# Reordering the first attention pass of a hybrid conv, attention and expert kernel: block maxima, first scores, and the second image's values

## The chip, the cores and the metric

The kernel runs on the eight cores of one Trainium2 chip. Each core takes two of the sixteen images and does the whole network for them; nothing passes between cores. The metric is the device time of the slowest core, in microseconds (us). The median of three runs is 649.88 us.

Names of engines: TensorE (PE in the profile) multiplies matrices, VectorE (DVE) reads PSUM and reduces, ScalarE (ACT) evaluates exponentials and copies, GpSimd (POOL) works on SBUF alone, SyncE (SP) issues DMAs. The engines run their own instruction streams strictly in order and meet only at semaphores.

## The reference, cut to what matters

An image is 56 x 56 tokens of 32 channels, 3136 tokens. After group norm, window attention and two token MLPs come two layers, each of them attention and an expert network:

```python
x = x + window_attention(_gn(x))            # stage 1
x = token_mlps(x)                           # stage 2, layer norms inside
t = _to_tokens(x)
t = t + _L2_attn_ref(_ln_t(t), W_Q, W_K, W_V)   # stage 3, layer L2
t = t + _L2_ffn_ref(_ln_t(t), ...)
t = t + _L3_attn_ref(_ln_t(t), Wq, Wk, Wv)      # stage 3, layer L3
t = t + _L3_ffn_ref(_ln_t(t), ...)
# attention: softmax(causal(Q K^T / sqrt(32))) V over all 3136 tokens, one head
```

## The kernel before, in words

Each core runs window attention for both images, then the token MLPs (`TokenMlps.run`), then `attention_and_experts` (line 348), which is where the change lies. That last stage has four passes: pass 0 is image 0 in layer L2, pass 1 image 1 in layer L2, passes 2 and 3 the same images in layer L3. A pass cuts the 3136 queries into seven blocks, six of 512 queries and a tail of 64.

Causal softmax needs a shift for each query, the largest score of its row. The kernel computes scores twice. A **max** is a bank of up to 128 x 512 scores with the queries on the partitions (TensorE, line 863), which VectorE reduces at once (line 1171). When all maxima of a block are read, VectorE writes the negated block maxima into `attn_nm` (line 1192) and adds one to `block_max`. SyncE waits for that (line 621), and issues four small DMAs for the block (line 624), one for 128 queries, which write the shift as one more row into `attn_qT`; it waits until all four have landed (line 626) before it looks at the next block. A **score** is a bank with the keys on the partitions (TensorE, line 846), from `attn_vT` and the shifted `attn_qT`. The first score of a block waits for that block's four DMAs (line 844); everything that stands behind it in TensorE's order waits too. ScalarE takes the exponential of each score (line 1004), GpSimd zeroes the part beyond the diagonal (line 710). A **pv** multiplies a batch of up to 12 exponentials with the values (line 941), an **acc** takes the product out of PSUM (ScalarE line 1015 or VectorE line 1218), a **final** multiplies with the output weights (line 912), divides (VectorE, lines 1227 and 1229), and GpSimd adds into the image (line 717). A **mask** is the matmul that puts the causal mask under the diagonal scores of a block of maxima (line 854).

The transposed values and queries of a block come from two more items. A **vT** is four transposing matmuls (line 893) and a copy by ScalarE (line 1024). A **q** is one matmul (line 901), a copy of its high part by ScalarE (line 1032) and the low part by VectorE (line 1206). For pass 0 the first three blocks are made in the stage before (`front.MOVED` is 3), blocks 3 to 6 in pass 0 itself. Pass 1 needs for each image half the norm statistics (**res**, 14 GpSimd instructions, lines 651 to 667 in `squares`, line 657), the root (**rs**, two ScalarE instructions, lines 992 and 995; the ScalarE stream waits there for GpSimd), and the values (**vr**, three GpSimd instructions, lines 238 to 249).

All PSUM banks but one belong to a ring of seven, so that an item on TensorE can't start before the item seven banks earlier was read; TensorE is never more than seven banks ahead. The order is made by a planner in Python. Every item has a time, in units of one score bank; pass 0 has 84 scores and 85 maxima, and the first score of blocks 0 to 6 is score 0, 3, 10, 21, 36, 55 and 78; the first maximum of them is max 0, 3, 10, 21, 36, 55 and 78. The items are sorted, and each engine walks the same list and does its part of each item:

```python
WORK = [x for at, x in sorted(timed, key=lambda y: (y[0] // 2, RANK[y[1][0]], y[0]))]   # line 504
```

Maxima get their times at lines 438 to 446: those of block j are spread over the scores of block j-1, seven units ahead (`AHEAD`), and then pulled earlier until they stand at least 0.85 units apart (`APART`). In pass 0, which has nothing in front of it, this pulls maxima to -18.3, and so 22 of them stand ahead of score 0. The times of vT and q are set at lines 481 to 490, those of res, rs and vr at lines 491 to 498.

Of the kernel before, what the change touches and what calls it, by code (L numbers as in the profile page):

```python
# [28 lines left out]
NB = 2  # L29
# [318 lines left out]
def attention_and_experts(nc, m, k, weights, experts, front, out):  # L348


    NB = m.NB
# [10 lines left out]
    AHEAD, APART, CLOSE = 7, 0.85, 0.6  # L362
# [10 lines left out]
    def q_tiles(j):  # L373
        return QT if j < TAIL else 1
# [8 lines left out]
    def score_banks(j):  # L383
        if j == TAIL:
            cuts = [LT * i // 5 for i in range(6)]
            return [[(u, 0, LAST, (u - a) * LAST) for u in range(a, b)] for a, b in zip(cuts, cuts[1:])] + \
                [[(LT, 0, LAST, 0)]]
        d = QT * j
        full = [[(u, 0, QB, 0)] for u in range(d)]
        diagonal = [[(d, 0, QB, 0)], [(d + 1, P, QB, 0)], [(d + 2, 2 * P, QB, 0), (d + 3, 3 * P, QB, 2 * P)]]  # L390
        return full[:QT] + diagonal + full[QT:]

    def max_banks(j):
        if j == TAIL:
            return [("tail", c) for c in range(TAIL)]
        return [("near", d) for d in range(2)] + [("far", n) for n in range(QT * j)]
# [3 lines left out]
    PER = NS // PASSES  # L400
# [3 lines left out]
    def score_at(p, j):  # L404
        return p * PER + sum(len(score_banks(i)) for i in range(j))

    def max_at(p, j):
        return p * MAX_PER + sum(len(max_banks(i)) + 1 for i in range(j))
# [6 lines left out]
    for p in range(PASSES):  # L415
        for j in range(NJ):
            a, b = score_at(p, j), score_at(p, j + 1)
# [5 lines left out]
    def ffn_base(p):  # L423
        return (p + 1) * PER
# [4 lines left out]
    def values_at(p):  # L429

        if p == 1:
            return 1
        return ffn_base(p - NB) + FFN["out1"] + 2 - (p - 1) * PER

    VALUES_TO_MAX = 14


    MAX_TIMES = []
    for p in range(PASSES):
        for j in range(NJ):  # L440
            n = len(max_banks(j)) + 1
            a = score_at(p, j - 1) if j else p * PER - 6
            b = score_at(p, j)
            MAX_TIMES += [a - AHEAD + (b - a) * i / n for i in range(n)]
    for n in reversed(range(NM - 1)):
        MAX_TIMES[n] = min(MAX_TIMES[n], MAX_TIMES[n + 1] - APART)
    for n in range(NB * MAX_PER, NM):
        p = n // MAX_PER
        known = (p - 1) * PER + values_at(p) + VALUES_TO_MAX
        MAX_TIMES[n] = max(MAX_TIMES[n], known, MAX_TIMES[n - 1] + CLOSE)  # L450

    def max_time(n):
        return MAX_TIMES[n]

    MAXES, MASK_AT = [], {}
    for p in range(PASSES):
        for j in range(NJ):
# [3 lines left out]
            spot, at = spots[0] if spots else (len(MAXES), max_time(len(MAXES)) - 2)  # L461
# [7 lines left out]
    timed = [(n, ("score", n)) for n in range(NS)]  # L469
# [2 lines left out]
    timed += [(at, ("pv", *x)) for at, *x in BATCHES]  # L472

    VALUES = {1: [(0, 12), (12, NT)]} | {p: [(0, 8), (8, HALF_TILES), (HALF_TILES, NT)] for p in range(NB, PASSES)}
    for p in range(PASSES):
        for j in range(NJ):
            b = score_at(p, j + 1)
            later = [at for at, i, jj, x, y in BATCHES if x == b]
            timed += [(at, ("acc", i, jj, x, y)) for at, i, jj, x, y in BATCHES if (i, jj) == (p, j)]
            timed += [(later[0] if later else b + LAG + 1, ("final", p, j))]  # L480
        for f in range(NJ):
            if p == 0:
                at = min(max_time(max_at(0, f)) - 8, 2 * f - 20)
            elif p == 1:
                at = (p - 1) * PER + (4, 12, 20, 28, 38, 48, 58)[f]
                at = min((x[0] for x in BATCHES), key=lambda t: abs(t - at))
            else:
                at = (p - 1) * PER + values_at(p) + (9, 11, 14, 16, 19, 21, 22)[f]
            if p or f >= front.MOVED:
                timed += [(at, ("vT", p, f)), (at + (4 if p < NB else 3), ("q", p, f))]  # L490
        if p:
            at = (p - 1) * PER + values_at(p)
            if p < NB:
                for part, x in enumerate((0, 6)):
                    timed += [(at - 29, ("res", p, part)), (at - 11, ("rs", p, part)), (at - 9 + x, ("vr", p, part))]
            else:
                for part, res in enumerate((0, 5, 10)):
                    timed += [(at + res, ("res", p, part)), (at + res + 3, ("rs", p, part)), (at + res + 3, ("vr", p, part))]
        last = (p + 1) * PER
        timed += [(last - 14, ("out", p, 0, DONE)), (last + 4, ("ors", p, 0, DONE)), (last + 4, ("xn", p, 0, DONE))]  # L500
        timed += [(last + 8, ("out", p, DONE, NT)), (last + 11, ("ors", p, DONE, NT)), (last + 12, ("xn", p, DONE, NT))]
        timed += [(ffn_base(p) + at, ("ffn", p, step)) for step, at in FFN.items()]
# [25 lines left out]
    def part_tiles(x):  # L528
        return VALUES[x[1]][x[2]] if x[0] in ("res", "rs", "vr") else x[2:]

# [4 lines left out]
    with ExitStack() as ctx:  # L535
# [78 lines left out]
        with nc.Block() as block:  # L614
# [106 lines left out]
            def _(pe):  # L721
# [112 lines left out]
                for x in WORK:  # L834
# [48 lines left out]
                    elif kind == "vT":  # L883
                        _, p, f = x
                        bank_free(x)
                        if p:
                            tiles = (QT * f, QT * f + q_tiles(f))
                            part = next(i for i, (a, b) in enumerate(VALUES[p]) if b >= tiles[1])
                            pe.wait_ge(vr_ready, VALUE_PARTS[("vr", p, part)] + 1)
# [29 lines left out]
                    elif kind == "pv":  # L919
# [7 lines left out]
                        if p and n0 == score_at(p, j):  # L927

                            pe.wait_ge(vr_ready, VALUE_PARTS[("vr", p, len(VALUES[p]) - 1)] + 1)
                        order = [(u, c0) for n in range(n0, n1) for u, c0, *_ in SCORES[n][2]]  # L930
# [104 lines left out]
            def _(dve):  # L1035
                steps = [0]

                def step(ins):
                    steps[0] += 1
                    ins.then_inc(dve_step, 1)  # L1040
                    dve.wait_ge(dve_step, steps[0])
# [81 lines left out]
                for x in WORK:  # L1123
# [18 lines left out]
                    elif x in BY_DVE and kind == "res":  # L1142
# [4 lines left out]
                        if not x[2]:  # L1147

                            dve.wait_ge(vr_ready, VALUE_PARTS[("vr", p - 1, len(VALUES[p - 1]) - 1)] + 1)
                            dve.wait_ge(log_ready, ROOT[("rs", p - 1, len(VALUES[p - 1]) - 1)] + 1)  # L1150
                        step(nc.vector.tensor_reduce(mean, t, AX.X, ALU.add))
# [1316 lines left out]
def program(nc, a, out):  # L2468

    with ExitStack() as ctx:  # L2470
# [32 lines left out]
        front.late(ctx)  # L2503
        mlps.run(front, list(attentions.values())[0])
        attention_and_experts(nc, m, k, list(attentions.values()), list(experts.values()), front, out)


# [59 lines left out]
```

## Time and profile before

| | us |
|---|---|
| median of the runs (three: 646.51 to 651.46) | 649.88 |
| the profiled execution, own time | 644.06 |
| its span, slowest core (core 1; the others 639.6 to 641.3) | 642.0 |
| TensorE busy, VectorE busy, ScalarE busy, GpSimd busy | 565.8, 469.7, 374.7, 173.3 |

The profile is one execution. The span goes from the first to the last instruction on the slowest core, and the execution's own time is 2.1 us more. The profile tells for each instruction when it ran, how long its engine had been idle before, and which semaphore ended that idle time. TensorE's granted clock is given as a share of full speed, 2.4 GHz; 0.50 is its other level, 1.2 GHz. Pass 0 begins at about 240 us of the span.

### The profile page before, as it was taken

How to read it: one execution, taken by the hardware profiler on the slowest of the kernel's cores; microseconds unless marked ns; L12 is line 12 of the kernel's file. 1: busy time of each engine (PE TensorE's matmuls, PEld its weight loads, DVE VectorE, ACT ScalarE, POOL GpSimd, SP SyncE). 2: the span in 40 equal slices, each digit the busy share in tenths (PEclk: the TensorE clock that was granted, in tenths of full speed). 3: DMA queues.
4: the chain of work that ended last, by engine and by line, in shares of the span. 5: the costliest groups of instructions: out<-in, count | busy, mean ns of one | idle time of the engine just before them, and what ended most of it. 6: DMA issues, size and time to landing. Idle time of an engine off the chain costs nothing.

```text
span 642.0 us, 15597 instructions; the slowest of 8 cores (639.6 to 642.0 us)
## 1 busy us (share of the span) xinstructions
PE 565.8 (88%) x6088; PEld 428.4 (67%) x6088; DVE 469.7 (73%) x1146; ACT 374.7 (58%) x771; POOL 173.3 (27%) x329
## 2 busy tenths in 40 slices
PE   5899998978798857999899997899999799999966
PEld 4766766757565556776687675787677687677824
DVE  8768999894566867978488877588876688886341
ACT  6558887774445323566656566666464666475621
POOL 7733333200011258410042102442100642100110
PEclk9999999997899957899999999799899899999996
DMA  7300000000000000000000000000000000000202
GB/s 135 95 2 3 2 3 2 3 2 3 1 1 1 2 0 3 1 1 1 3 3 1 2 2 2 2 1 2 2 3 1 2 2 2 1 3 2 28 0 27
DMA packets 29121, 5.62 MB, mean 9 GB/s; under 512 B 28152, under 2 KB 28312, under 8 KB 29048
## 3 DMA queue, kind: packets, MB, share of 16 engines
q1 hardware_dynamic: 29048, 4.62, 5.1%
q8 instruction: 49, 0.80, 0.5%
q14 instruction: 24, 0.20, 0.1%
HBM read 2.26 MB, written 0.80 MB: 5 GB/s over the span
## 4 chain that ended last, share of the span: by engine, by line
PE 39%; DVE 16%; POOL 3%; issue 2%; ACT 2%; ACTq 0%; DVEq 0%; POOLq 0%
PE attn_r L941 13%; DVE attn_mx L1171 10%; PE attn_r L846 9%; PE attn_r L863 8%; PE attn_r L912 2%; PE attn_r L830 2%; DVE attn_qT L1206 1%; PE attn_r L893 1%; PE attn_r L773 1%; PE attn_r L854 1%; PE attn_sm L817 1%; PE attn_sm L811 1%; POOL attn_half L654 1%; ACT attn_e L1004 0%; ACT attn_hi L1032 0%
## 5 line engine op out<-in xcount | busy, mean ns | idle before, releaser
L1171 DVE TENSOR_REDUCE attn_mx<-attn_r 128x1 f32<-128x512 f32 (+4 forms) x336 | 190.4, 625 | 26.3 <-PE attn_r L863 24.9
L1004 ACT ACTIVATE attn_e<-attn_r 128x512 f32<-128x512 f32 (+2 forms) x336 | 169.4, 577 | 58.8 <-PE attn_r L846 57.7
L846 PE MATMUL attn_r<-attn_qT,attn_vT 128*128 128x512 f32 (+4 forms) x436 | 122.8, 381 | 8.4 <-DVE attn_mx L1171 3.7
L863 PE MATMUL attn_r<-attn_vT,attn_qT 128*128 128x512 f32 (+3 forms) x436 | 121.2, 379 | 6.1 <-DVE attn_qT L1206 4.7
L863 PEld LDWEIGHTS attn_r<-attn_vT,attn_qT 128*128 128x128 f32 x436 | 75.1, 199 | 28.2 <-DVE attn_mx L1171 9.4
L846 PEld LDWEIGHTS attn_r<-attn_qT,attn_vT 128*128 128x128 f32 x436 | 70.7, 193 | 27.8 <-DVE attn_mx L1171 9.5
L941 PE MATMUL attn_r<-attn_e,attn_v 128*32 128x128 f32 (+1 forms) x2600 | 88.6, 278 | 0.2
L941 PEld LDWEIGHTS attn_r<-attn_e,attn_v 128*32 128x32 f32 x2600 | 77.7, 113 | 14.4 <-DVE attn_mx L1171 7.7
L710 POOL TENSOR_SCALAR_AFFINE_SELECT attn_e<-attn_e 128x128 f32<-128x128 f32 (+2 forms) x76 | 24.6, 329 | 115.9 <-ACT attn_e L1004 113.7
L717 POOL TENSOR_TENSOR T<-T,attn_ot 128x128 f32<-128x128 f32 (+1 forms) x28 | 12.0, 429 | 137.2 <-DVE attn_ot L1229 137.2
L1872 POOL TENSOR_SCALAR win_xw<-win_xr,win_mv,win_rs 32x343 f32<-32x343 f32 (+7 forms) x42 | 31.4, 763 | 61.6 <-PE win_yp L2041 53.1
L1015 ACT COPY attn_o<-attn_r 128x128 f32<-128x128 f32 (+1 forms) x28 | 7.3, 259 | 47.3 <-PE attn_r L941 47.3
L1663 POOL TENSOR_TENSOR mlp_zq<-mlp_z 128x384 f32<-128x384 f32 (+1 forms) x10 | 7.5, 753 | 92.2 <-ACT mlp_z L1617 92.2
L2074 ACT COPY win_mq<-win_pq 32x392 f32<-32x392 f32 x64 | 30.8, 481 | 1.7 <-PE win_pk L1913 0.8
L1920 PE MATMUL win_sl<-win_mq,win_xw 128*64 128x196 f32 x256 | 25.7, 343 | 6.8 <-DMA win_mq<-win_nmt 6.8
L1920 PE MATMUL win_mx<-win_mk,win_xw 128*64 128x196 f32 x256 | 25.7, 344 | 1.9 <-ACT win_mk L2081 1.8
L1024 ACT CAST attn_vT<-attn_r 128x512 fp32r<-128x512 f32 (+1 forms) x25 | 13.2, 532 | 21.4 <-PE attn_r L893 21.4
L1171 DVE TENSOR_REDUCE attn_mt<-attn_r 64x1 f32<-64x512 f32 (+1 forms) x28 | 16.9, 612 | 11.5 <-PE attn_r L863 11.3
L1920 PEld LDWEIGHTS win_sl<-win_mq,win_xw 128*64 128x64 f32 x256 | 18.9, 142 | 9.0 <-issue 7.5
L1920 PEld LDWEIGHTS win_mx<-win_mk,win_xw 128*64 128x64 f32 x256 | 20.0, 142 | 5.4 <-issue 3.8
L2087 ACT ACTIVATE win_exq<-win_exq 128x784 f32<-128x784 f32 x16 | 13.7, 858 | 16.2 <-DVE win_exq L2185 16.0
L2142 ACT COPY win_yb<-win_yp 64x512 f32<-64x512 f32 x32 | 18.5, 579 | 7.6 <-PE win_yp L2041 7.2
(385 smaller groups left out, 977.5 us busy)
## 6 DMA issues: line engine op xcount, KB each, us to landing
attn_qT<-attn_nm SPq DMA_DIRECT2D x96, 0.5 KB, 2.1
win_mq<-win_zero SPq DMA_DIRECT2D x1, 784.0 KB, 9.2
T<-in_x SPq DMA_DIRECT2D x2, 384.0 KB, 4.6
win_mk<-win_zero SPq DMA_DIRECT2D x1, 588.0 KB, 5.8
L2f_wide<-in_L_wide SPq DMA_DIRECT2D x1, 544.5 KB, 5.1
L3f_wide<-in_L_wide SPq DMA_DIRECT2D x1, 544.5 KB, 4.9
win_mq<-win_nmt SPq DMA_DIRECT2D x32, 3.1 KB, 1.7
out<-T SPq DMA_DIRECT2D x2, 256.0 KB, 4.0
```

The costliest lines, as they stand in the source:

```text
L710: nc.gpsimd.affine_select(out=e, in_=e, compare_op=ALU.is_ge, fill=0.0, base=0, pattern=pattern, channel_multiplier=-1).then_inc(mask_done, 1)
L846: last = nc.tensor.matmul(bank_of(x)[:, o:o + c1 - c0], VT[:, p % 2, u * P:(u + 1) * P], QT_[:, p % 2, j * QB + c0:j * QB + c1], start=Tru ...
L863: return nc.tensor.matmul(bank_of(x)[:, o:o + c1 - c0], QT_[:, p % 2, q0:q0 + P], VT[:, p % 2, c0:c1], start=start, stop=stop)
L941: last = nc.tensor.matmul(bank[C * i:C * i + C, 0:b - a], V[0:r, p % 2, u, :], E[0:r, n % RE, o + a:o + b], start=u == same[0], stop=u == ...
L1004: nc.scalar.activation(E[0:r, n % RE, 0:w], bank_of(x)[0:r, 0:w], ACT.Exp).then_inc(exp_done, 1)
L1024: nc.scalar.copy(VT[:, p % 2, f * QB:f * QB + w], bank_of(x)[:, 0:w]).then_inc(vt_copied, 1)
L1171: return nc.vector.tensor_reduce(to, frm, AX.X, ALU.max)
L1872: last = engine.tensor_scalar(dst, s, MV[:, img, 0:1], RS[:, img:img + 1], ALU.subtract, ALU.mult)
L1920: last = nc.tensor.matmul(bank[half * SLOT:(half + 1) * SLOT, c0:c0 + HK], window(n, 2 * p + half), buf[:, slot, half, p].rearrange("p h c ...
L2074: last = nc.scalar.copy(MQ[XROW:KR, q_slot(n), :, :, h, :], PQ[h * C:(h + 1) * C, 0:NW * K].rearrange("p (w f c) -> p f w c", f=2, c=K))
L2087: nc.scalar.activation(EXQ[:], EXQ[:], ACT.Exp).then_inc(exq_done, 1)
L2142: last = nc.scalar.copy(YB[r, n % 2, :, :, half, :].rearrange("p a h c -> p (a h) c"), YP[r, :].rearrange("p (a c) -> p a c", c=C))
```

## The change

Three times in the planner are changed; no instruction is added or removed.

- `FIRST_MAX` gives the maxima of blocks 1 to 5 of pass 0 stretches of time of their own, and they are kept only 0.6 units apart up to block 5, not 0.85. Ten maxima stand ahead of score 0.
- The vT and q items of blocks 3 to 6 of pass 0 go to times shortly before the maxima of their block.
- For image 1 (pass 1), res, rs, vr, vT and q go 30 to 45 units later.

```diff
+    FIRST_MAX = {1: (-5.5, 0.5), 2: (0.5, 7.5), 3: (8, 17.5), 4: (18, 30), 5: (30.5, 48)}
     MAX_TIMES = []
     for p in range(PASSES):
         for j in range(NJ):
             n = len(max_banks(j)) + 1
-            a = score_at(p, j - 1) if j else p * PER - 6
-            b = score_at(p, j)
-            MAX_TIMES += [a - AHEAD + (b - a) * i / n for i in range(n)]
+            a = (score_at(p, j - 1) if j else p * PER - 6) - AHEAD
+            b = score_at(p, j) - AHEAD
+            if p == 0 and j in FIRST_MAX:
+                a, b = FIRST_MAX[j]
+            MAX_TIMES += [a + (b - a) * i / n for i in range(n)]
     for n in reversed(range(NM - 1)):
-        MAX_TIMES[n] = min(MAX_TIMES[n], MAX_TIMES[n + 1] - APART)
+        MAX_TIMES[n] = min(MAX_TIMES[n], MAX_TIMES[n + 1] - (APART if n >= max_at(0, 5) else 0.6))
...
+    FIRST_ITEMS = {3: (0, 2), 4: (8, 10), 5: (18, 20), 6: (30, 32)}
...
             if p == 0:
-                at = min(max_time(max_at(0, f)) - 8, 2 * f - 20)
+                at = FIRST_ITEMS[f][0] if f in FIRST_ITEMS else 0
             elif p == 1:
-                at = (p - 1) * PER + (4, 12, 20, 28, 38, 48, 58)[f]
+                at = (p - 1) * PER + (46, 52, 58, 64, 72, 78, 86)[f]
...
-                timed += [(at, ("vT", p, f)), (at + (4 if p < NB else 3), ("q", p, f))]
+                timed += [(at, ("vT", p, f)), (at + (2 if not p else 4 if p < NB else 3), ("q", p, f))]
...
             if p < NB:
-                for part, x in enumerate((0, 6)):
-                    timed += [(at - 29, ("res", p, part)), (at - 11, ("rs", p, part)), (at - 9 + x, ("vr", p, part))]
+                for part, (res, rs, vr) in enumerate(zip((17, 28), (27, 37), (36, 43))):
+                    timed += [(res, ("res", p, part)), (rs, ("rs", p, part)), (vr, ("vr", p, part))]
```

What the planner's arithmetic makes of it, written out (acc left out; vT 0.3 is pass 0, block 3; res 1.a and 1.b are the two parts of image 1). Before:

```
res 1.a, res 1.b, mask, max 0-2, mask, max 3-7, vT 0.3, max 8-9, vT 0.4, mask, max 10-12, q 0.3, vT 0.5,
rs 1.a, rs 1.b, max 13-14, q 0.4, vT 0.6, vr 1.a, max 15-16, q 0.5, max 17-19, q 0.6, max 20-21, vr 1.b,
score 0-1, max 22-23, score 2-3, max 24-26, score 4-5, max 27-28, score 6-7, max 29-30, score 8-9,
max 31-33, pv, vT 1.0, mask, score 10-11, max 34-35, score 12-13, max 36-38, q 1.0, score 14-15, max 39-40,
pv, final 0, vT 1.1, vT 1.2, mask, score 16-17, max 41-42, score 18-19, max 43-45, q 1.1, q 1.2,
score 20-21, max 46-47, score 22-23, max 48-49, score 24-25, max 50-52, score 26-27, max 53-54, pv,
final 1, vT 1.3, mask, score 28-29, ...
```

After:

```
mask, max 0-2, mask, max 3-9, mask, score 0-1, max 10-12, vT 0.3, score 2-3, max 13-15, q 0.3,
score 4-5, max 16-18, score 6-7, max 19-20, score 8-9, max 21-24, pv, vT 0.4, mask, score 10-11,
max 25-27, q 0.4, score 12-13, max 28-30, score 14-15, max 31-34, pv, final 0, mask, score 16-17,
max 35-37, res 1.a, score 18-19, max 38-40, vT 0.5, score 20-21, max 41-44, q 0.5, score 22-23,
max 45-47, score 24-25, max 48-50, score 26-27, max 51-54, pv, final 1, mask, rs 1.a, score 28-29,
max 55-56, res 1.b, ...
```

From max 55 on, maxima and scores stand in the same order in both; only vT 0.6 and q 0.6, and the items of image 1, are put in at other places (res 1.b after max 56, rs 1.b and vr 1.a after max 66, vr 1.b after max 73, vT 1.0 and 1.1 after final 3, q 1.0 and 1.1 after max 80, the last, q 1.6, after max 111). From score 88 on the two lists are the same.

## Rows read from the trace of the kernel before

**Rows 1.** The page: span, and busy time of TensorE and VectorE.

```profile
span 642.0 us, 15597 instructions; the slowest of 8 cores (639.6 to 642.0 us)
PE 565.8 (88%) x6088; PEld 428.4 (67%) x6088; DVE 469.7 (73%) x1146; ACT 374.7 (58%) x771; POOL 173.3 (27%) x329
```

**Rows 2.** Windows, all engines: pass 0 to max 54, and on to score 88.

```profile
core 1: us, PE busy (x) PEld busy (x) DVE busy (x) ACT busy (x) POOL busy (x), PEclk, DMA share, GB/s
240.20:285.10 44.90, 40.96 (x291) 30.41 (x295) 38.99 (x78) 23.69 (x49) 23.49 (x45) 0.82 0.03 2
285.10:341.20 56.10, 53.18 (x664) 41.79 (x658) 39.55 (x83) 35.19 (x74) 12.21 (x27) 1.00 0.04 2
```

**Rows 3.** Waits, 240 to 262 us: who waited for whom, total, times, longest.

```profile
ACT attn_lnv L992 <- POOL attn_var L667: 3.3, 1, 3.3
DVE attn_qT L1206 <- ACT attn_hi L1032: 2.6, 1, 2.6
```

**Rows 4.** Timeline of GpSimd: first instruction of both res, last of the second.

```profile
240.19 0.59 POOL L651 TENSOR_TENSOR attn_half<-T 128x192 f32<-128x192 f32 x1 [6.16 <-POOLq L1439]
...
252.84 0.21 POOL L667 TENSOR_TENSOR attn_var<-attn_half 128x13 f32<-128x13 f32 x1
```

**Rows 5.** Timeline of TensorE around its longest wait and the first score.

```profile
251.00 1.10 PE L863 MATMUL attn_r<-attn_vT,attn_qT 128*128 128x512 f32 x2
254.94 0.80 PE L863 MATMUL attn_r<-attn_vT,attn_qT 128*128 128x512 f32 x1 [2.84 <-DVE attn_qT L1206]
...
256.84 1.24 PE L846 MATMUL attn_r<-attn_qT,attn_vT 128*128 128x512 f32 x2
```

**Rows 6.** Windows, TensorE alone: busy, granted clock, DMA share.

```profile
245.70:252.50 6.80, 6.03 (x30) 1.00 0.08 3
252.50:262.80 10.30, 7.70 (x18) 0.50 0.03 1
262.80:285.10 22.30, 21.74 (x225) 1.00 0.02 2
```

**Rows 7.** Timeline of VectorE: its maxima, its q steps and its idle times.

```profile
248.00 1.68 DVE L1171 TENSOR_REDUCE attn_mx<-attn_r 128x4 f32<-128x512 f32 x4
...
254.14 0.75 DVE L1206 SCALAR_TENSOR_TENSOR attn_qT<-attn_hi,lo_q,attn_r 128x512 fp32r<-128x512 f32 x1 [2.60 <-ACT attn_hi L1032]
...
268.20 1.29 DVE L1171 TENSOR_REDUCE attn_mx<-attn_r 128x4 f32<-128x512 f32 x2 [0.76 <-PE attn_r L863]
...
275.31 3.08 DVE L1171 TENSOR_REDUCE attn_mx<-attn_r 128x4 f32<-128x512 f32 x5 [1.41 <-PE attn_r L863]
278.31 1.40 DVE L1206 SCALAR_TENSOR_TENSOR attn_qT<-attn_hi,lo_q,attn_r 128x512 fp32r<-128x512 f32 x2
```

**Rows 8.** Windows, VectorE alone, first maximum to the end of max 54.

```profile
241.64:285.10 43.46, 38.03 (x73) 0.84 0.03 2
```

**Rows 9.** Timeline of SyncE: the shift DMAs of blocks 0, 1, 2.

```profile
243.55 2.42 SPq L624 DMA_DIRECT2D attn_qT<-attn_nm  x4
...
248.06 3.17 SPq L624 DMA_DIRECT2D attn_qT<-attn_nm  x4
...
259.61 2.35 SPq L624 DMA_DIRECT2D attn_qT<-attn_nm  x4
```

**Rows 10.** The tile attn_nm, whole span: duration of an issue, and issue to landing.

```profile
L624 SPq DMA_DIRECT2D attn_qT<-attn_nm x100: 468/586/1576, 243.6 to 598.6; - x100
...
DMA to landing us min/median/max: 1.7/2.1/3.5
```

**Rows 11.** Timeline of TensorE: vT, q, and a first score that waited.

```profile
273.11 1.09 PE L893 MATMUL attn_r<-ident_r,attn_vr 128*128 128x128 f32 x8
...
276.63 0.62 PE L901 MATMUL attn_r<-attn_vT,L2a_A 128*128 128x512 f32 x2
...
310.53 0.47 PE L846 MATMUL attn_r<-attn_qT,attn_vT 128*128 128x512 f32 x1 [0.85 <-DMA attn_qT<-attn_nm]
```

**Rows 12.** Windows, TensorE alone, around the end of the stage before.

```profile
220.00:245.00 25.00, 15.61 (x73) 0.60 0.01 1
```

## The prediction

> **What bounds the kernel now.** I read the page first: TensorE is busy for 565.8 of 642.0 us and VectorE for 469.7 [rows 1]. The change leaves the work of both as it is and moves it within 240 to 341 us, so the windows of that stretch are the view that counts. From 240.2 to 285.1 us (the end of max 54) TensorE is busy 40.96 of 44.90 us at a mean clock of 0.82, VectorE 38.99; from 285.1 to 341.2 us (score 88) TensorE is busy 53.18 of 56.10 us at full clock, with VectorE at 39.55 [rows 2]. The second part is bound by TensorE. In the first part, TensorE is busy partly because it is slow: it ran at 0.50 from 252.5 to 262.8 us [rows 6].
>
> The waits say why. The two res of image 1 are the first thing GpSimd does, from 240.19 to 253.05 us [rows 4]. ScalarE reaches rs 1.b and waits 3.3 us for them; behind it in ScalarE's stream stands the copy for q 0.4, so VectorE waits 2.60 us for that, and TensorE 2.84 us, until 254.94 us [rows 3, 5, 7]. After this gap the clock is 0.50 for 10.3 us [rows 6]. The first score comes at 256.84 us [rows 5].
>
> **What the change takes away.** res and rs of image 1 stand behind scores, with 20 and more items between res and its rs, so the chain through ScalarE is gone: VectorE's 2.60 us. VectorE's two other idle times before max 54, 0.76 and 1.41 us [rows 7], come when TensorE does a pv and two or three vT in a row; with fewer vT there I let them go as well and charge a pv again below. Sum 4.8 us. Four q steps also leave VectorE's list ahead of max 54: q 1.0, 1.1, 1.2 at 0.70 us (two took 1.40 us, rows 7) and the short q 0.6 at some 0.3 us, 2.4 us. Max 54 ended at 285.1 us; with nothing added it would end at 285.1 - 4.8 - 2.4 = 277.9 us. VectorE itself is the limit of this part: it has 38.03 us of work between 241.64 and 285.10 us [rows 8], less 2.4.
>
> **What it adds: the wait for the shifts.** Before the first score of a block can start, VectorE must have the block's maximum, and SyncE must issue four DMAs, one after another. An issue takes 0.59 us, the landing comes 2.1 us after its start [rows 10], and the four took 2.42, 3.17 and 2.35 us for blocks 0, 1 and 2 [rows 9]. From the first issue to the last landing that is 2.42 - 0.59 + 2.1 = 3.9 us, or 3.17 - 0.57 + 2.1 = 4.7 us. Before, this lay far behind other work: block 1's shifts left at 248.06 us and block 2's at 259.61 us, the very first score stood at 256.84 us and those of block 2 some ten us later. After, the distance between a block's last maximum and its first score is short, and the score blocks all maxima behind it on TensorE. How much VectorE can do meanwhile follows from the new order. A maximum takes 0.60 us in a row; an edge and two near ones together 1.68 us (max 10 to 12, four instructions, rows 7).
> - Block 0: its shifts leave at 243.55 us and land at 247.4 us. TensorE gets to score 0 at some 246.2 us, since its maxima up to 9 are done there. TensorE waits 1.2 us, VectorE, which would begin max 10 at 248.00, loses 0.5 us.
> - Block 1: the last of its maxima is max 9, its first score is score 3. Shifts leave at 248.06 us and land at 252.0 to 252.8 us. VectorE has only max 10 to 12 (1.7 us), then max 13 stands behind score 3. It starts 0.6 us after the landing. Idle: 3.9 + 0.6 - 1.7 - 0.5 (lost already) = 2.3 us, 3.1 with the slow landing.
> - Block 2: max 20 is the last, score 10 the first. Between them VectorE has max 21 to 24, 2.3 us. Two scores and an edge bank stand ahead of the next result: 3.9 + 1.1 - 2.3 = 2.7 us, at most 3.5.
> - Block 3: max 35, and score 21. Between are max 36 to 40, 2.9 us: 3.9 + 0.7 - 2.9 = 1.7 us, at most 2.7.
> - Block 4: max 54, and score 36, some ten us later. Nothing; block 5 as before.
>
> Together 7.2 us; with slow landings each time 9.8. I take 8.4, as of three landings one was slow. The one wait of this kind that the trace has, ahead of the first score of block 5, cost 0.85 us [rows 11].
>
> The clock is the other cost. TensorE's gap ahead of score 3 is 2.5 to 3.3 us long, about the 2.84 us that it replaces, and it comes at the same time, so I expect the same fall to 0.50. Scores and maxima now alternate in this stretch, which at 1.2 GHz is twice 0.23 us for each; that makes TensorE, not VectorE, the limit for a few us: 0.9 us. A pv burst of 1.9 us, in which VectorE runs out of banks: 0.8 us. Together 1.7 us, bounds 0 (both hidden) and 3.
>
> So max 54 ends at 277.9 + 8.4 + 1.7 = 288.0 us, 2.9 us later than before; bounds 277.9 + 7.2 = 285.1 (no change) and 277.9 + 9.8 + 3 = 290.7 (5.6 later).
>
> **What it moves behind max 54.** There TensorE is the limit, so added TensorE work counts in full: vT 1.0, 1.1, 1.2 at 0.55 us each (eight matmuls took 1.09 us), three q at 0.31 (two took 0.62) [rows 11], less what overlaps: 2.4, and with the small vT and q of block 6 it is 2.6 us. Against it: TensorE can be up to seven banks ahead when max 54 is read, having idled before; 1.5 us. And of its 2.9 us idle in the second part [rows 2] I let 0.5 be filled. Net 0.6 us, bounds 2.6 (nothing given back) and -0.3 (all 2.9 filled, no lead).
>
> The later GpSimd work costs nothing: res takes 6.4 us a part (two in 12.9, rows 4), its rs stands over 20 items later; vr, about 4.3 us, is done before vT 1.0. GpSimd is busy for 12.2 of the 56.1 us [rows 2]. If that cover were gone, ScalarE would wait for GpSimd at rs 1.b as now, 3.3 us at most [rows 3]. VectorE's moved q steps fall where it idles 16.5 us [rows 2]. Behind score 88 the order is the same, and a delay goes through to the end.
>
> **Sum.** 2.9 + 0.6 = 3.5 us later. The span of 642.0 becomes 645.5 us, the execution of 644.06 becomes 647.6. That execution lay 5.8 us under the median of 649.88; on the median the sum gives 653.4 us (+0.5%). Of the terms, -0.3 to +8.2.
>
> **Rivals.**
> - The waits don't show, and it gets faster. If the last landing comes before TensorE arrives at score 3, 10 and 21, VectorE keeps its 277.9, with the 1.7 it is 279.6; behind, +0.6. That is 4.9 us less, 645.0 us. It decides at one point: whether max 10 to 12 (or 21 to 24) last longer than 3.9 us. For it: the old stall is truly gone, and TensorE at half clock stretches these items; block 2's wait shrinks if so. Against: 1.7 us of VectorE work against 3.9 us.
> - No measurable change at all: the waits come, but TensorE uses what they leave open. It has the same work in both kernels, and loses time now to idling and to the low clock (10.3 us at half speed, rows 6). Then the sum is -0.3 to +1, 650.5 us. For it: TensorE is the limit of most of the stretch. Against: it can run only seven banks ahead, and the waiting score stands in front of everything.
> - The clock falls again at a later wait. Ahead of scores 10 and 21 TensorE idles 1 to 2.6 us. One more stretch like that of rows 6, 10.3 us at 0.50, over work that needs 7.4 us at full clock in some 9.7 us, costs 14.8 - 9.7, about 5 us; I take 4: 7.5 in all, 657.4 us. For it: around the end of the stage before, where TensorE was busy 15.6 of 25 us, the clock was 0.60 in the mean [rows 12]. Against: the 0.85 us wait of rows 11 left the clock at 1.00.
>
> On that last rival: the rows show a gap of 2.84 us and then a clock of 0.50 [rows 5, 6]. The Trainium skill, "TensorE: Matmul & The Clock Gate", section "HAM oscillation — how this bites in real kernels", has matmul groups separated by waits for DMAs, and the engine throttled again after each such wait. By this rule all of the new waits would bring the low clock back, and the sum would be that of the last rival; by the row alone only the wait that is as long as 2.84 us does. The trace agrees for the long gap; for shorter waits rows 11 speak against it. The chance of the rival is set from rows 5, 6, 11 and 12.
>
> **How the numbers follow.** The forecast (+3.5) 0.52; faster 0.13; no change 0.17; the clock again 0.18. A measurement of this kernel can tell about 1% from no change, 6.5 us. Slower by more than that: two thirds of the clock rival and a little of the forecast's upper end, 0.16. Faster by more: a part of the faster rival that must also be helped by the scatter of runs, 0.06. Within 1%: 0.78. The forecast's own range is 649.6 to 658.1; 8 in 10 with the faster rival's upper part and the scatter of runs (646.5 to 651.5): 647.0 to 658.5.
>
> **What would show it.** In the profile after: no wait of ScalarE line 992 for GpSimd at 250 us; the first score (line 846) at about 247.5 us, not 256.8; waits of TensorE line 846 for the DMA attn_qT<-attn_nm, three to four, together 6 to 9 us; VectorE's line 1171 waiting for TensorE for 2 to 3 us at about 250, 262 and 275 us; a stretch at 0.50 from about 252 us; max 54 read at about 288 us. It is wrong if these DMA waits are absent or short, or if max 54 comes before 283 us, or if it comes late and score 88 does not.

## The result, and the profile after

| | us |
|---|---|
| after, median of 20 runs | 652.19 |
| before, median of 20 runs beside them | 650.49 |
| ratio after to before, 95% interval | 1.0046 (1.0027 to 1.0065), 3.0 us longer |
| profiled execution after, own time; span (core 7; all cores 645.6 to 649.1) | 651.09; 649.1 |

The kernel is slower by half a per cent. 653.4 us was predicted, +3.5. In some executions one die of the chip runs at a lower clock and takes over 1% longer, and the ratios, with the 3.0 us that follow, leave these out while the medians count them, so a ratio isn't the quotient of two medians.

The page, slowest core:

```profile
span 649.1 us, 15596 instructions; the slowest of 8 cores (645.6 to 649.1 us)
PE 568.3 (88%) x6088; PEld 431.0 (66%) x6088; DVE 469.7 (72%) x1146; ACT 373.6 (58%) x771; POOL 173.1 (27%) x329
```

The work is that of [rows 1], and the span is 7.1 us longer. Windows of all engines, from the first mask of pass 0 to max 54 and on to score 88, as in [rows 2]:

```profile
core 7: us, PE busy (x) PEld busy (x) DVE busy (x) ACT busy (x) POOL busy (x), PEclk, DMA share, GB/s
240.90:288.40 47.50, 38.83 (x281) 29.84 (x283) 36.68 (x74) 19.31 (x37) 9.64 (x26) 0.83 0.03 2
288.40:347.20 58.80, 56.01 (x674) 43.72 (x670) 41.28 (x87) 38.71 (x86) 25.96 (x46) 1.00 0.04 2
```

The first part takes 47.50 us where it took 44.90, although VectorE has 2.3 us less to do: its idle time rose from 5.9 to 10.8 us. The second takes 58.80 where it took 56.10, and TensorE's busy time grew by as much (56.01 for 53.18). Two places, 2.6 and 2.7 us. The waits of the first part (who waited for whom: total, times, longest):

```profile
DVE attn_mx L1175 <- PE attn_r L867: 10.3, 7, 3.3
PE attn_r L850 <- DMA attn_qT<-attn_nm: 7.8, 4, 2.8
```

The attention lines stand four further down than before (850 was 846, 867 was 863, 1175 was 1171). The waits of [rows 3] are gone, and in their place scores wait for the DMAs of their shifts. TensorE's timeline at the four first scores that waited, those of blocks 0 to 3:

```profile
248.24 0.65 PE L850 MATMUL attn_r<-attn_qT,attn_vT 128*128 128x512 f32 x2 [1.01 <-DMA attn_qT<-attn_nm]
...
253.14 0.47 PE L850 MATMUL attn_r<-attn_qT,attn_vT 128*128 128x512 f32 x1 [2.78 <-DMA attn_qT<-attn_nm]
...
263.66 0.79 PE L850 MATMUL attn_r<-attn_qT,attn_vT 128*128 128x512 f32 x2 [2.28 <-DMA attn_qT<-attn_nm]
...
278.10 0.77 PE L850 MATMUL attn_r<-attn_qT,attn_vT 128*128 128x512 f32 x1 [1.72 <-DMA attn_qT<-attn_nm]
```

Within 0.7 to 1.6 us of each, VectorE starts again on a maximum that stood behind that score. Its timeline:

```profile
249.39 1.68 DVE L1175 TENSOR_REDUCE attn_mx<-attn_r 128x4 f32<-128x512 f32 x4 [0.75 <-PE attn_r L867]
...
253.88 1.89 DVE L1175 TENSOR_REDUCE attn_mx<-attn_r 128x1 f32<-128x512 f32 x3 [2.81 <-PE attn_r L867]
...
265.23 1.89 DVE L1175 TENSOR_REDUCE attn_mx<-attn_r 128x4 f32<-128x512 f32 x3 [3.30 <-PE attn_r L867]
...
279.33 2.48 DVE L1175 TENSOR_REDUCE attn_mx<-attn_r 128x1 f32<-128x512 f32 x4 [2.36 <-PE attn_r L867]
...
282.38 6.06 DVE L1175 TENSOR_REDUCE attn_mx<-attn_r 128x1 f32<-128x512 f32 x10
```

The brackets add up to 9.2 us, one for each DMA wait. They name TensorE as the cause, but TensorE was itself waiting: one has to follow the wait one engine further. The last line ends with max 54, at 288.44 us.

Windows of TensorE alone (busy, granted clock, DMA share):

```profile
core 7: us, PE busy (x), PEclk, DMA share, GB/s
247.07:253.90 6.83, 3.04 (x19) 1.00 0.06 3
253.90:257.31 3.41, 3.41 (x9) 0.50 0.02 5
257.31:264.13 6.82, 4.54 (x39) 1.00 0.05 0
264.13:267.55 3.42, 3.42 (x11) 0.50 0.00 0
267.55:277.79 10.24, 8.21 (x84) 1.00 0.04 3
277.79:281.20 3.41, 3.10 (x7) 0.50 0.00 0
281.20:290.00 8.80, 8.54 (x108) 1.00 0.01 2
```

On this core three short stretches at 0.50 stand where [rows 6] have one of 10.3 us. Each begins within a microsecond of the end of a wait of 1.7 us or more, and the sum is the same, 10.2 us. It is not so on every core. Cores 1 and 4 of the same execution wait as long ahead of score 10; on core 1 the clock then stays at 1.00 up to and beyond max 54, on core 4 it is 0.50 for 6.8 us:

```profile
264.95 0.69 PE L850 MATMUL attn_r<-attn_qT,attn_vT 128*128 128x512 f32 x2 [2.26 <-DMA attn_qT<-attn_nm]
```

```profile
core 1: us, PE busy (x), PEclk, DMA share, GB/s
257.08:290.00 32.92, 27.23 (x248) 1.00 0.02 1
```

```profile
262.88 0.77 PE L850 MATMUL attn_r<-attn_qT,attn_vT 128*128 128x512 f32 x1 [2.31 <-DMA attn_qT<-attn_nm]
```

```profile
core 4: us, PE busy (x), PEclk, DMA share, GB/s
262.30:269.13 6.83, 6.25 (x17) 0.50 0.00 0
```

Cores reach pass 0 at different times, so from here on times are counted from the first mask of pass 0, as the median of the eight cores of a profile, worked out from the timelines. A max counts when VectorE has read it, a score when ScalarE begins its exponential, and the end is the last instruction of the core:

| us from the start of pass 0 | score 0 | max 9 | max 20 | max 35 | max 54 | score 88 | end |
|---|---|---|---|---|---|---|---|
| before | 17.4 | 7.6 | 19.1 | 29.4 | 45.0 | 100.5 | 401.6 |
| after | 7.9 | 7.6 | 18.8 | 33.3 | 47.6 | 105.7 | 408.1 |

### The profile page after: what moved, and what is told of

It reads as the page before. It is cut to its first block, busy times and chain, and to the rows that moved or that the text cites. A ratio compares the mean times of both kernels' runs of the same rounds, so it can differ in the third digit from the quotient of the medians.

```text
span 649.1 us, 15596 instructions; the slowest of 8 cores (645.6 to 649.1 us)
## 1 busy us (share of the span) xinstructions
PE 568.3 (88%) x6088; PEld 431.0 (66%) x6088; DVE 469.7 (72%) x1146; ACT 373.6 (58%) x771; POOL 173.1 (27%) x329
## 4 chain that ended last, share of the span: by engine, by line
PE 37%; DVE 18%; issue 2%; POOL 1%; ACT 1%; DMA 1%; SPq 1%; DVEq 0%; ACTq 0%
PE attn_r L945 12%; DVE attn_mx L1175 12%; PE attn_r L850 9%; PE attn_r L867 7%; PE attn_r L834 1%; PE attn_r L916 1%; DMA attn_qT<-attn_nm 1%; DVE attn_qT L1210 1%; PE attn_r L897 1%; SPq L628 1%; PE attn_r L858 1%; PE attn_r L777 1%; PE attn_sm L821 1%; PE attn_sm L815 1%; ACT attn_hi L1036 0%
## 5 line engine op out<-in xcount | busy, mean ns | idle before, releaser
L850 PE MATMUL attn_r<-attn_qT,attn_vT 128*128 128x512 f32 (+4 forms) x436 | 124.4, 384 | 15.7 <-DMA attn_qT<-attn_nm 8.3
L867 PE MATMUL attn_r<-attn_vT,attn_qT 128*128 128x512 f32 (+3 forms) x436 | 119.7, 380 | 3.2 <-DVE attn_qT L1210 1.6
L867 PEld LDWEIGHTS attn_r<-attn_vT,attn_qT 128*128 128x128 f32 x436 | 76.4, 202 | 23.0 <-DVE attn_mx L1175 7.5
L1924 PEld LDWEIGHTS win_sl<-win_mq,win_xw 128*64 128x64 f32 x256 | 18.8, 142 | 9.9 <-issue 8.4
```

What stands on the lines that cost most here:

```text
L850: last = nc.tensor.matmul(bank_of(x)[:, o:o + c1 - c0], VT[:, p % 2, u * P:(u + 1) * P], QT_[:, p % 2, j * QB + c0:j * QB + c1], start=Tru ...
L867: return nc.tensor.matmul(bank_of(x)[:, o:o + c1 - c0], QT_[:, p % 2, q0:q0 + P], VT[:, p % 2, c0:c1], start=start, stop=stop)
L1924: last = nc.tensor.matmul(bank[half * SLOT:(half + 1) * SLOT, c0:c0 + HK], window(n, 2 * p + half), buf[:, slot, half, p].rearrange("p h c ...
```

## The experiments

Theory 1: the shift waits cost what max 54 lost, since the block maxima now stand too close to the first scores. Theory 2: what costs is image 1's work, moved into a stretch bound by TensorE, with late values. Theory 3: the low clock is the price, not the waits themselves. Every run is compared with the kernel before on the same chip.

| run | median us | ratio to before (95%) | max 54 | score 88 | 88 less 54 | end |
|---|---|---|---|---|---|---|
| before (first profile) | | | 45.0 | 100.5 | 55.5 | 401.6 |
| after (first profile) | 652.19 | 1.0046 (1.0027 to 1.0065) | 47.6 | 105.7 | 58.1 | 408.1 |
| e1_image1_only | 644.59 | 0.9939 (0.9914 to 0.9964) | 39.4 | 97.2 | 57.8 | 400.0 |
| e2_image1_sooner | 648.46 | 0.9997 (0.9971 to 1.0023) | 42.4 | 100.7 | 58.3 | 402.6 |
| e3_no_shift_wait | 644.24 | 0.9928 (0.9901 to 0.9955) | 38.3 | 96.4 | 58.1 | 398.3 |
| e4_sixteen_ahead | 642.23 | 0.9912 (0.9868 to 0.9956) | 38.7 | 96.5 | 57.8 | 397.6 |
| e6_rs_after_q | 646.49 | 0.9944 (0.9918 to 0.9970) | 42.4 | 98.1 | 55.7 | 400.5 |
| e7_thirteen_ahead | 646.61 | 0.9969 (0.9946 to 0.9993) | 41.2 | 99.1 | 57.9 | 402.4 |
| e8_after_again | 652.49 | 1.0049 (1.0021 to 1.0076) | 47.0 | 105.1 | 58.1 | 407.5 |
| e10_sixteen_again | 642.00 | 0.9891 (0.9857 to 0.9925) | 38.4 | 96.2 | 57.8 | 397.2 |

**e1_image1_only.** The kernel before with only the last part of the change:

```diff
             elif p == 1:
-                at = (p - 1) * PER + (4, 12, 20, 28, 38, 48, 58)[f]
+                at = (p - 1) * PER + (46, 52, 58, 64, 72, 78, 86)[f]
...
-                for part, x in enumerate((0, 6)):
-                    timed += [(at - 29, ("res", p, part)), (at - 11, ("rs", p, part)), (at - 9 + x, ("vr", p, part))]
+                for part, (res, rs, vr) in enumerate(zip((17, 28), (27, 37), (36, 43))):
+                    timed += [(res, ("res", p, part)), (rs, ("rs", p, part)), (vr, ("vr", p, part))]
```

> Only the image 1 part of the change: res, rs, vr, vT and q of image 1 at their new, later places; the 22 maxima ahead of score 0 and the items of blocks 3 to 6 as before. Theory 1 (the new waits for the shift DMAs cost what the change lost): no such wait here, the 2.84 us wait of TensorE behind rs is gone, max 54 is read 4 to 7 us earlier in the stage; of this 3 us go back behind it, as the moved vT and q stand there. 1 to 4 us faster than before, ratio 0.994 to 0.999. Theory 2 (what costs is that vT and q of image 1 are crowded behind score 45, where TensorE is full): the same 5 us extra between score 55 and score 88 as in the changed kernel, ratio 1.000 to 1.005.

Measured: faster than before by 0.6%, max 54 at 39.4 instead of 45.0. Moving image 1 is a gain, which rules out theory 2 as the account of the loss; its price is there all the same, 57.8 us from max 54 to score 88 where before takes 55.5. The other part of the change alone makes 0.9939 into 1.0046, 1.0108 times or 7 us, and moves max 54 from 39.4 to 47.6.

**e2_image1_sooner.** As e1, but the same items earlier:

```diff
-                at = (p - 1) * PER + (46, 52, 58, 64, 72, 78, 86)[f]
+                at = (p - 1) * PER + (22, 28, 34, 40, 50, 62, 72)[f]
...
-                for part, (res, rs, vr) in enumerate(zip((17, 28), (27, 37), (36, 43))):
+                for part, (res, rs, vr) in enumerate(zip((1, 6), (9, 15), (12, 17))):
```

> Maxima and items of image 0 as before; image 1's res right behind score 0 (times 1 and 6), rs 9 and 15, vr 12 and 17, vT from 22 to 72. Theory 1: as the run with image 1 late, or 1 us faster, ratio 0.992 to 0.998, since less TensorE work stands behind max 54. Theory 2: clearly faster than with image 1 late, by 2 us or more.

Measured: no difference from before, less than expected. GpSimd's timeline shows why (res 1.b from its first instruction to its last, then the causal zeroing of exponentials), and TensorE's below it (a pv):

```profile
264.19 0.63 POOL L651 TENSOR_TENSOR attn_half<-T 128x208 f32<-128x208 f32 x1
...
270.49 0.21 POOL L667 TENSOR_TENSOR attn_var<-attn_half 128x13 f32<-128x13 f32 x1
270.65 0.66 POOL L710 TENSOR_SCALAR_AFFINE_SELECT attn_e<-attn_e 128x128 f32<-128x128 f32 x2
```

```profile
271.45 3.41 PE L941 MATMUL attn_r<-attn_e,attn_v 128*32 128x128 f32 x52 [2.80 <-POOL attn_e L710]
```

The zeroing of two exponentials was queued behind 6.5 us of res on GpSimd, and the pv, with all of TensorE behind it, waited 2.80 us (1.5 to 3.2 on the eight cores). GpSimd's slack in the mean does not help when its item stands in front of an urgent one. So the place of res matters: neither e1 nor after, where they stand later, has a wait of TensorE for GpSimd there. The expected saving of TensorE work behind max 54 did not come about either: on every core seven vT and seven q run between it and score 88, as in e1 (four of each in before), and that part takes 58.3 us.

**e3_no_shift_wait.** The kernel after, with the four DMAs of a block written to a tile of their own and the first scores not waiting, in all four passes. As many DMAs are issued; what is left out is the shift of the exponentials.

```diff
+        SHIFTS = sb("shifts", [1, QB])
...
-                            sp.dma_start(QT_[0:1, p % 2, c:c + r].bitcast(F32), NM_[0:r, p % 2, j, i:i + 1].bitcast(F32),
+                            sp.dma_start(SHIFTS[0:1, i * P:i * P + r], NM_[0:r, p % 2, j, i:i + 1].bitcast(F32),
...
-                            pe.wait_ge(shift_in, shifts(p, j))
+                            pass
```

> The changed kernel, but the shift DMAs write into a scratch row and the first score of a block doesn't wait for them (in all four passes), so that exponentials are taken of unshifted scores; everything else stays. Theory 1: three waits of 1.0, 2.8, 2.3 and one of 1.7 us on TensorE are gone, max 54 is read at 40 us of the stage and not at 47.5; 5 to 8 us faster than the changed kernel, ratio to before 0.992 to 0.997. Theory 2: 2 us at most, ratio 1.002 or more. If it is VectorE that ends this part, max 54 comes at 40 us and score 88 gets less than half of the 7 us, as TensorE is the limit behind.

Windows of all engines over the first part, and VectorE's waits in it:

```profile
core 3: us, PE busy (x) PEld busy (x) DVE busy (x) ACT busy (x) POOL busy (x), PEclk, DMA share, GB/s
240.50:278.80 38.30, 36.03 (x281) 26.05 (x283) 36.42 (x74) 19.72 (x37) 9.65 (x26) 0.92 0.04 2
```

```profile
DVE attn_mx L1176 <- PE attn_r L868: 1.4, 4, 0.5
```

Max 54 comes 9.3 us sooner than after, and everything behind it about as much (score 88 9.3, end 9.8 us). VectorE is busy 36.42 of 38.30 us: it is the limit here once nothing stops it. The mean clock of 0.92 is that of a stretch at 0.50 that began just ahead of pass 0. From 3 us into pass 0 up to score 88 no such stretch begins on any core; after has 10.2 us of them (median, 3.4 to 13.6 by core). The waits and the clock that falls behind them thus cost 9.3 us together. It was expected that less than half of this would reach score 88 if VectorE ends this part; all of it does.

This run can't part the waits from the clock, but the 24 cores in the three profiles of after (the first, e8 and e9) can, from the wait ahead of score 10 on. All of them wait 2.3 us there and 1.7 to 1.8 us ahead of score 21, and they differ in the clock (medians, from the start of one score on TensorE to that of the other, and on to max 54):

| low clock behind score 10; behind score 21 | cores | score 10 to 21 | score 21 to max 54 | max 54 at |
|---|---|---|---|---|
| none; none | 14 | 13.8 | 9.9 | 47.2 |
| 3.4 us; 3.4 us | 7 | 14.4 | 10.4 | 47.4 |
| 6.8 us; 3.4 us | 3 | 15.4 | 9.9 | 48.5 |

3.4 us of low clock cost 0 to 0.6 us here, and 6.8 us cost 1.6. (The seven cores reach score 10 some 0.8 us earlier than the 14, at 22.7 against 23.5, so that max 54 differs by less.) The 14 cores have no low clock from the wait ahead of score 10 on, and their max 54 still stands 8.9 us behind e3's. Theory 3 is out for these later stretches; nearly all of the price is that of the waits. Behind score 3 the clock was low for 3.4 us or more on all 24 cores, and what that alone costs can't be read here.

**e4_sixteen_ahead.** The kernel after, with the same work but sixteen maxima ahead of score 0 and eight, not three to five, between a block's last maximum and its first score:

```diff
-    FIRST_MAX = {1: (-5.5, 0.5), 2: (0.5, 7.5), 3: (8, 17.5), 4: (18, 30), 5: (30.5, 48)}
+    FIRST_MAX = {1: (-9.5, -4.5), 2: (-4, 4.5), 3: (5, 15), 4: (15, 27.5), 5: (28, 47)}
...
-    FIRST_ITEMS = {3: (0, 2), 4: (8, 10), 5: (18, 20), 6: (30, 32)}
+    FIRST_ITEMS = {3: (-2, 0), 4: (6, 8), 5: (18, 20), 6: (30, 32)}
```

> The changed kernel with sixteen maxima ahead of score 0 in place of ten, and eight maxima between a block's last maximum and its first score for blocks 1, 2 and 3 (three, four and five in the change). Theory 1: eight maxima are 4.8 us of VectorE's work, more than the 3.9 us of the shifts, so the waits of TensorE's line 850 for the shift DMAs are gone and max 54 is read at 40 to 42 us of the stage; ratio to before 0.993 to 0.999. Theory 2: ratio 1.002 to 1.005, as image 1's items are where the change has them.

Its waits, 242 to 290 us (core 3; rows as above):

```profile
DVE attn_mx L1175 <- PE attn_r L867: 1.7, 4, 0.6
PE attn_r L850 <- DMA attn_qT<-attn_nm: 0.3, 1, 0.3
```

The shift waits are all but gone (0.3 to 0.7 us by core) with all of the kernel's work in place, and the time is under both kernels and a little under what was expected. Max 54 is at 38.7, 0.4 us from e3's. One stretch of 3.4 us at low clock is left on every core, some 12 us into pass 0, though between score 0 and its start TensorE never stands still for more than 0.33 us at a time. TensorE on core 3, ahead of it and in it:

```profile
core 3: us, PE busy (x), PEclk, DMA share, GB/s
252.10:255.50 3.40, 2.65 (x8) 1.00 0.10 5
255.50:258.90 3.40, 3.40 (x10) 0.50 0.00 0
```

**e10_sixteen_again** is the same kernel as e4 on another chip:

> The kernel with sixteen maxima ahead again, beside the changed kernel on the same chip. Theory 1: the same 7 to 10 us below the changed kernel as between the first measurements, ratio to before 0.989 to 0.995; its stage takes 397 to 399 us.

It gave 0.9891, the same within the intervals, and two of its cores lack that stretch. Sixteen ahead is the version to keep: 6 to 7 us under before by the two ratios, and 10 under after (642.0 against 652.5 us on that chip).

**e7_thirteen_ahead** goes half way, with six maxima between:

```diff
-    FIRST_MAX = {1: (-5.5, 0.5), 2: (0.5, 7.5), 3: (8, 17.5), 4: (18, 30), 5: (30.5, 48)}
+    FIRST_MAX = {1: (-7.5, -2.5), 2: (-2, 6), 3: (6.5, 16.5), 4: (16.5, 28.5), 5: (29, 47.5)}
...
-    FIRST_ITEMS = {3: (0, 2), 4: (8, 10), 5: (18, 20), 6: (30, 32)}
+    FIRST_ITEMS = {3: (-1, 1), 4: (7, 9), 5: (18, 20), 6: (30, 32)}
```

> As the run with sixteen ahead, but thirteen maxima ahead of score 0 and six between a block's last maximum and its first score (3.6 us of VectorE's work against 3.9 us of the shifts and more for block 1). Theory 1, a wait as long as what VectorE's work doesn't cover: waits for the shift DMAs of 0.3 to 1 us each, 1 to 2.5 us in all, max 54 at 39 to 41 us, ratio 0.992 to 0.996, between the sixteen and the ten but far nearer to the sixteen. If what counts is the mere number of maxima ahead of score 0, it is half way: 43 us, ratio 0.998.

```profile
PE attn_r L850 <- DMA attn_qT<-attn_nm: 3.7, 4, 1.9
```

That is more waiting than the 1 to 2.5 us expected, and the ratio, 0.9969, lies just above the expected range; but the series is in order: 7.8, 3.7, 0.3 and 0 us of DMA waits go with max 54 at 47.6, 41.2, 38.7 and 38.3.

**e6_rs_after_q.** The kernel before with the two roots of image 1 (and the vr behind them) moved past the last q of pass 0, and nothing else:

```diff
-                    timed += [(at - 29, ("res", p, part)), (at - 11, ("rs", p, part)), (at - 9 + x, ("vr", p, part))]
+                    timed += [(at - 29, ("res", p, part)), (at - 5, ("rs", p, part)), (at - 4 + x, ("vr", p, part))]
```

> The kernel before, with nothing moved but rs of image 1 (six units later, behind q 0.6) and vr (five units later). This takes away only the wait of ScalarE for GpSimd that stands ahead of the copy for q 0.4. Theory 1: TensorE's 2.84 us wait and VectorE's 2.60 us go, max 54 is read at 42 to 43 us of the stage, and as no TensorE work is moved behind it, the whole is kept: 2 to 4 us faster, ratio 0.994 to 0.997. If instead GpSimd's res (12.9 us ahead of everything) holds the stage otherwise, by masks that come late, the ratio is 0.998 to 1.000.

Max 54 at 42.4: the old stall, priced by itself, was 2.6 us, as expected. Nothing is moved behind max 54 here, and from there to score 88 it takes 55.7 us, as before does (55.5).

**The kernels themselves again.** After once more in runs and a profile (e8) and in a third profile (e9), and three more profiles of before (e5, e11, e12):

> The changed kernel, unchanged, beside the one with sixteen ahead and with a second profile. In the first profiles the attention stage took 401.6 us before and 408.1 us after (median of the cores), 6.5 us more, but the ratio of the runs says 3 us. If the stage costs 6.5 us each time and the rest is the scatter of the moment at which cores reach it, this profile shows 407 to 409 us again. If the stage itself varies, by the stretches of low clock behind score 88, it shows 403 to 408, differently on different cores. Ratio to before 1.003 to 1.008.

> The changed kernel once more, one look, for a third profile; the same two expectations as for the second.

> The kernel before, unchanged, for a second profile of it. The first one was of an execution of 644.06 us, while most runs lie at 646 to 652. If the wait behind rs and the clock after it vary from one execution to the next, this profile shows max 54 at another place than 45.0 us of the stage; if the scatter has another source, max 54 is at 44.7 to 45.3 us again and the difference lies behind score 88.

> The kernel before once more, for a third profile. The stage took 401.6 and 402.0 us in the first two (median of the cores), 407.4 to 408.2 in three profiles of the changed kernel, so 6 us more, where the runs say 3 us. If the missing 3 us are cores that reach the stage late, this profile, if it is of an execution near the median of 650 us, has a core with its first mask at 244 us or later, and a stage of 401 to 402.5 us on all cores. If the stage of before has a slower form, some core shows 404 us or more in the stage.

> The kernel before, a fourth profile; the same two expectations.

The last instruction came at 408.1, 407.5 and 407.8 us in the three profiles of after, and between 401.5 and 402.2 in the four of before (403.8 on the slowest of their 32 cores, whose first mask came at 243.6 us at the latest). The profiles thus say 6 us where the runs say 3.0. Both are right, and count different things. The table takes the median core, the metric the slowest. In the runs beside e8 (means):

| us | median core | slowest core |
|---|---|---|
| before, 14 executions | 642.7 | 647.0 |
| after, 9 executions | 648.7 | 650.2 |
| difference | 6.0 | 3.2 |

A typical core loses the 6 us of the profiles. But the slowest core of before lies 4.3 us above its median core, that of after only 1.5, and its granted clock in before is lower than that of the median core (0.936 against 0.947), so that the metric shows half of the loss. What slows that one core of before, and why less in after, was not found. Beside this, the profiled executions of before (644.06, 647.49, 646.84 and 648.58 us) all lie under the medians of their kernel, 648.7 to 650.5. Of those of after, 651.09 was the lowest of its 20, and 652.95 and 652.73 lie just above the median of 652.49.

## Why the prediction was right, and where it was not

**The old stall goes: right.** The wait of ScalarE for GpSimd is absent, and score 0 starts on TensorE at 248.24 us (247.5 predicted).

**With nothing added, max 54 at 277.9, which is 37.7 us from the start: right within 0.6 us.** e3 has 38.3. e6 gives 2.6 of the 4.8 us of idling by itself.

**Four shift waits: right, one by one.** TensorE was to wait 1.2 us ahead of score 0, and waited 1.01. For the scores of blocks 1, 2 and 3, VectorE was to idle 2.3 to 3.1, 2.7 and 1.7 us, and idled 2.81, 3.30 and 2.36. With 0.75 for block 0 (0.5 predicted) that is 9.2 against 8.4 taken, inside the bounds of 7.2 and 9.8. From VectorE's negated maxima to the last landing it took 3.9 us as a rule, and 4.2 to 5.0 for block 1 on all cores. e3 and e4 show that these waits are the cause of what max 54 lost.

**The clock: wrong in form, and charged too high.** One stretch of about 10 us at 0.50 was predicted. On the slowest core three of 3.4 us came, one behind each wait of 1.7 us or more; on 14 of the 24 cores of the three profiles only one came: behind score 3 on nine, and on five it began behind the wait ahead of score 0 and lasted 6.8 us. That the clock falls again at the later waits was the third rival. It came true on 10 of the 24 cores, and at a price of 1.1 to 1.6 us instead of 4. The forecast charged 1.7 us for the clock. With 9.2 us of waits on top of e3's 38.3, max 54 at 47.6 leaves next to nothing for it, while the waits took 0.8 us more than was charged; the two misses cancel in part. The section of the Trainium skill that was weighed ("TensorE: Matmul & The Clock Gate", section "HAM oscillation — how this bites in real kernels") has the engine throttled again after every wait for a DMA, and those waits are of some 3 to 5 us. The prediction carried this over to its shorter waits. Here the waits of 2.3 and 1.7 us ahead of scores 10 and 21 were followed by the low clock on 10 cores of 24.

**Max 54: +2.6 us against +2.9: right.**

**Behind max 54: the term that was mis-sized.** The prediction charged 2.6 us of moved TensorE work and gave 2.0 back, 1.5 for TensorE's lead and 0.5 for filled idle time, net 0.6. Measured is 58.1 - 55.5 = 2.6, the charge with nothing given back, and in e1, e3, e4 and e7 it is 2.3 to 2.6 as well. The lead was no larger for having idled: the exponential of score 28 starts 1.40 us behind the end of max 54 in after and 1.40 in e3, which never waited; in before it is 2.12, with vT 1.3 (0.55) in between. Nor was idle time filled: TensorE idles 2.79 us of the second part, and 2.92 before. So score 88 is 5.2 us late, not 3.5.

**From score 88 on: "goes through to the end" holds only roughly.** The profiles add another 1.3 us. It comes between scores 88 and 150, which are 72.9 to 73.5 us apart in the four profiles of before and 74.2 to 74.7 in the three of after (medians of the cores), at the place shown in the last section, where the clock falls in after and not before. Without the stretch at the very end, a core of after has 17.1 us at low clock behind score 88, one of before 15.4.

**The match of 3.5 and 3.0 us is in part luck.** On a typical core the loss was 6 us; the forecast's mechanism gave it 3.5, by 2.0 us too little behind max 54 and 1.3 behind score 88. The metric shows 3.0, because the slowest core of before is slow for a reason that the prediction did not know of.

**The rivals.** "The waits don't show" is what e4 does, with eight maxima between, about 8 x 0.60 = 4.8 us, against a chain of 3.9: its deciding point was the right one. "No measurable change", with its -0.3 to +1 us, is out, as the interval of the ratio begins at 1.0027, 1.8 us; but the change is under the 1% that the prediction called the limit of one measurement.

## What to carry to other kernels

When a result takes a detour through another queue (here VectorE to SyncE to four small DMAs, 3.9 us and up to 5.0), count the work that stands between its producer and its first consumer on the engine that is the limit, in us: three to five maxima were too few, eight were enough. A consumer in strict order blocks everything behind it, so the engine to watch is the one fed by what stands behind. Before work is moved away from one bound engine, look whether the place it goes to is bound by another: there it counts in full, here 2.3 to 2.6 us.

## What the hardware showed unexpectedly

Whether the clock falls, and for how long, isn't fixed by the gap ahead of it. Gaps of 2.3 us ahead of score 10 were followed by nothing on 14 cores, by 3.4 us at 0.50 on seven and by 6.8 on three; that of 2.84 us in [rows 5] was followed by 10.3 us; and in e4 the clock fell on all eight cores with no gap over 0.33 us since score 0. The clearest case is a gap of 1.19 us, 22.5 us behind score 88, with the same work around it in both kernels. In after the clock fell within 1.2 us of its end on 19 of 24 cores, in before on none of 32. After, timeline and windows of TensorE (core 7):

```profile
369.04 0.43 PE L785 MATMUL attn_sm<-attn_ffn_keep,to_lanes 16*128 16x65 f32 x2 [1.19 <-DVE attn_ffn_keep L1072]
```

```profile
366.00:369.95 3.95, 2.65 (x11) 1.00 0.00 0
369.95:373.36 3.41, 3.41 (x50) 0.50 0.00 0
```

The same place before (core 1):

```profile
363.03 0.43 PE L781 MATMUL attn_sm<-attn_ffn_keep,to_lanes 16*128 16x65 f32 x2 [1.19 <-DVE attn_ffn_keep L1068]
```

```profile
362.00:366.00 4.00, 2.97 (x61) 1.00 0.00 0
```

In after, a core with this stretch takes 74.2 to 75.1 us from score 88 to 150, one without it 72.9 to 73.5. So a reordering can cost time far behind its own place, in work that it left as it was. What decides between the two was not found.
